# Attention on one core: the next batch's scores one head per slot, row maxima in two halves, value pieces in pairs

## What was changed

S runs one head in each of the 16 slots. The maxima are split, transposed, copied and sent by DMA in two halves of eight heads: the first half of batch `b+1` within step `b`, the second half at the start of step `b+1`, with `QS` rows 8 to 15 awaited only at slot 8. The pieces of values run two at a time, in odd slots. The projection of queries moves from slot 0 to 3 and its copy from slot 1 to 4; the projection of keys moves from slot 1 to 2 and its copy from slot 1 to 2; the second parts move from slot 3 to 6 (queries) and 5 (keys). The SyncE queue's order of parking, stacks and maxima is otherwise kept.

```diff
-            NP = sa("NP", [128, 2, 3, SH], BF16)
-            NR = sa("NR", [128, 2, SH])
-            MT = sa("MT", [3 * SH, 2, TP], BF16)
+            NP = sa("NP", [128, 2, 2, 3, SH // 2], BF16)
+            NR = sa("NR", [128, 2, SH // 2])
+            MT = [sa(f"MT{g}", [3 * SH // 2, 2, TP], BF16) for g in range(2)]
...
-            TWICE = (0, 1, 3, 5, 8, 9)
-            NEXT_SLOTS = SH - len(TWICE)
-            SLOT = {"queries": 0, "keys": 1, "values": 6, "variances": 10, "turn maxima": 11,
-                    "output": 15, "inverse 2": 0, "queries copied": 1, "keys copied": 1, "inverse 3": 3,
-                    "values copied": 6, "squares": 7, "inverse 0": 7, "rstd": 10, "maxima copied": 11,
-                    "inverse 1": 11, "scale 2": 2, "queries second": 3, "keys second": 3, "scale 3": 6,
-                    "scale 0": 8, "head norm": 10, "scale 1": 14, "residual": 15}
-
-            def coming(s):
-
-                first = s + sum(s > t for t in TWICE)
-                return range(first, first + (2 if s in TWICE else 1)) if s < NEXT_SLOTS else ()
+            SLOT = {"turn second half": 1, "queries": 3, "keys": 2, "values": 6, "variances": 10, "turn first half": 10,
+                    "output": 15, "inverse 2": 0, "queries copied": 4, "keys copied": 2, "inverse 3": 3, "second half copied": 1,
+                    "values copied": 6, "squares": 7, "inverse 0": 7, "rstd": 10, "first half copied": 11,
+                    "inverse 1": 12, "scale 2": 2, "queries second": 6, "keys second": 5, "scale 3": 6,
+                    "split first half": 8, "scale 0": 9, "head norm": 11, "scale 1": 14, "residual": 15}
+            HALF = SH // 2
...
-                def max_rows(t):
-                    sp.wait_ge(max_copied, t.n + 1)
+                def max_rows(t, g):
+                    sp.wait_ge(max_copied, t.n * 2 + (g + 1))
                     for s in range(3):
-                        sp.dma_start(QS[t.p][STACK + s:STACK + s + 1, :, :], MT[SH * s:SH * s + SH, :, :].rearrange("h j t -> h (j t)")).then_inc(max_rows_in, 16)
+                        sp.dma_start(QS[t.p][STACK + s:STACK + s + 1, HALF * g:HALF * g + HALF, :],
+                                     MT[g][HALF * s:HALF * s + HALF, :, :].rearrange("h j t -> h (j t)")).then_inc(max_rows_in[g], 16)
...
-                    max_rows(Signal(0, 0))
+                    max_rows(Signal(0, 0), 0)
 
                 def step(b, front, nxt, tail):
+                    max_rows(b, 1)
                     if front:
                         park(b.next(2))
                         stack(b.next(2), 0)
                     if nxt:
-                        max_rows(b.next(1))
+                        max_rows(b.next(1), 0)
                     if front:
                         stack(b.next(2), 1)
...
-                def turn_maxes(t):
-
-                    pe.wait_ge(v_copied, t.n + 1)
-                    wait_apart(pe, max_parts, t.n + 1, pe_passed)
+                def turn_maxes(t, g):
+
+                    if g == 0:
+                        pe.wait_ge(v_copied, t.n + 1)
+                    else:
+                        pe.wait_ge(max_copied, t.n * 2 + 1)
+                    wait_apart(pe, max_parts, t.n * 2 + (g + 1), pe_passed)
                     for j in range(2):
-                        tr = nc.tensor.transpose(bank_bf16(7)[0:3 * SH, TP * j:TP * j + TP], NP[:, j].rearrange("p s h -> p (s h)"), identb[:])
+                        tr = nc.tensor.transpose(bank_bf16(7)[0:3 * HALF, TP * j:TP * j + TP], NP[:, g, j].rearrange("p s h -> p (s h)"), identb[:])
                     tr.then_inc(max_turned, 1)
...
                 def scores_turned(t, s):
-                    if s == 0:
-                        pe.wait_ge(max_rows_in, t.n * 48 + 48)
+                    if s % HALF == 0:
+                        pe.wait_ge(max_rows_in[s // HALF], t.n * 48 + 48)
...
-                    project_v(Signal(0, 0))
+                        if n == GATES_AHEAD + 3:
+                            project_v(Signal(0, 0))
+                        if n == GATES_AHEAD + 4:
+                            pe.wait_ge(ones_made, 3)
+                            turn_maxes(Signal(0, 0), 0)
                     for s in range(2 * (GATES - GATES_AHEAD), SH):
                         scores(Signal(0, 0), s)
 
                     pe.wait_ge(gates_used, GATES)
-                    pe.wait_ge(ones_made, 3)
-                    turn_maxes(Signal(0, 0))
...
                 def step(b, front, nxt, tail):
                     for s in range(SH):
                         scores_turned(b, s)
                         if nxt:
-                            for head in coming(s)[0:1]:
-                                scores(b.next(1), head)
+                            scores(b.next(1), s)
+                        if s == SLOT["turn second half"]:
+                            turn_maxes(b, 1)
                         if s == SLOT["queries"] and front:
                             project_q(b.next(2))
                         if s == SLOT["keys"] and front:
...
                             project_v(b.next(1))
                         if s == SLOT["variances"] and tail:
                             head_variance(b.next(-1))
-                        if s == SLOT["turn maxima"] and nxt:
-                            turn_maxes(b.next(1))
+                        if s == SLOT["turn first half"] and nxt:
+                            turn_maxes(b.next(1), 0)
                         if s == SLOT["output"] and tail:
                             project_out(b.next(-1))
-                        if s >= 4:
-                            values(b, s // 4 - 1, s % 4)
-                        elif tail:
-                            values(b.next(-1), 3, s)
-                        if nxt:
-                            for head in coming(s)[1:]:
-                                scores(b.next(1), head)
+                        if s % 2:
+                            for piece in (s % 4 - 1, s % 4):
+                                if s >= 4:
+                                    values(b, s // 4 - 1, piece)
+                                elif tail:
+                                    values(b.next(-1), 3, piece)
...
-                def max_copy(t):
-                    act.wait_ge(max_turned, t.n + 1)
-                    after(act, max_rows_in, t.n * 48)
-                    nc.scalar.activation(MT[:].rearrange("h j t -> h (j t)"), bank_bf16(7)[0:3 * SH, 0:NTP], ACT.Copy).then_inc(max_copied, 1)
+                def max_copy(t, g):
+                    act.wait_ge(max_turned, t.n * 2 + (g + 1))
+                    after(act, max_rows_in[g], t.n * 48)
+                    nc.scalar.activation(MT[g][:].rearrange("h j t -> h (j t)"), bank_bf16(7)[0:3 * HALF, 0:NTP], ACT.Copy).then_inc(max_copied, 1)
...
-                        if s == SLOT["maxima copied"] and nxt:
-                            max_copy(b.next(1))
+                        if s == SLOT["first half copied"] and nxt:
+                            max_copy(b.next(1), 0)
+                        if s == SLOT["second half copied"]:
+                            max_copy(b, 1)
...
-                def split_max(t):
-                    vec.wait_ge(maxes_taken, t.n * 16 + 16)
-                    after(vec, max_turned, t.n)
-                    nm = NM[:].rearrange("p h j -> p j h")
-                    chain.at = t.n * 3
-                    chain.link(nc.vector.tensor_copy(NP[:, :, 0, :], nm))
-                    chain.link(nc.vector.tensor_tensor(NR[:], nm, NP[:, :, 0, :], ALU.subtract))
-                    chain.link(nc.vector.tensor_copy(NP[:, :, 1, :], NR[:]))
-                    nc.vector.tensor_tensor(NP[:, :, 2, :], NR[:], NP[:, :, 1, :], ALU.subtract).then_inc(max_parts, 1)
+                def split_max(t, g):
+                    vec.wait_ge(maxes_taken, t.n * 16 + HALF * (g + 1))
+                    after(vec, max_turned, t.n * 2 + (g - 1))
+                    nm = NM[:, HALF * g:HALF * g + HALF].rearrange("p h j -> p j h")
+                    part = NP[:, g]
+                    chain.at = t.n * 6 + 3 * g
+                    chain.link(nc.vector.tensor_copy(part[:, :, 0, :], nm))
+                    chain.link(nc.vector.tensor_tensor(NR[:], nm, part[:, :, 0, :], ALU.subtract))
+                    chain.link(nc.vector.tensor_copy(part[:, :, 1, :], NR[:]))
+                    nc.vector.tensor_tensor(part[:, :, 2, :], NR[:], part[:, :, 1, :], ALU.subtract).then_inc(max_parts, 1)
...
                 def step(b, front, nxt, tail):
                     for s in range(SH):
+                        if s == SLOT["split first half"] and nxt:
+                            split_max(b.next(1), 0)
                         if nxt:
-                            for head in coming(s):
-                                take_max(b.next(1), head)
+                            take_max(b.next(1), s)
```

(28 more changed lines are left out.)

## The program it belongs to

```python
def _L0_attn_ref(x, Wq, Wkv, Wout, bout, Wg, bg, lq1, lk1, lq2, lk2, ln_gamma, ln_beta):
    ...
    q = q.reshape(b, n, 2 * H, DH).transpose(0, 2, 1, 3) * scale
    k = k.reshape(b, n, 2 * H, DH).transpose(0, 2, 1, 3)
    v = v.reshape(b, n, H, 2 * DH).transpose(0, 2, 1, 3)
    dots = jnp.einsum('bhid,bhjd->bhij', q, k)
    attn = jax.nn.softmax(dots, axis=-1)
    lam = lam1 - lam2 + LAMBDA_INIT
    attn = attn.reshape(b, H, 2, n, n)
    attn = attn[:, :, 0] - lam * attn[:, :, 1]
    out = jnp.einsum('bhij,bhjd->bhid', attn, v)
    ...
    return out @ Wout + bout
```

## Baseline

| what | before |
| --- | --- |
| median of three executions | 756.55 us |
| the profiled execution | 756.89 us, span 755.1 us |
| busy share of the span: PE, DVE, ACT, POOL | 77%, 59%, 61%, 20% |
| attention's steps, first T to last T | about 97 to 437 us |
| one step in the middle, T of slot 0 to T of the next slot 0 | 205.69 to 227.46, 21.77 us |
| busy in that step: PE, DVE, ACT, POOL | 21.77, 14.38, 17.21, 6.01 us, granted clock 1.00 |
| maxima DMAs (line 609) | 3 a batch, issued in 1.79 us, 1.9 us from an issue to its landing |
| first T after the prologue | 96.86 us; the last stack DMAs issue at 90.64 for 1.80 us, the maxima's at 93.26 |

### One profiled run, no edit

The page is one execution under the profiler, slowest core; times in us unless marked ns, Lnnn a source line. Parts: engine busy times, 40 slices in busy tenths (PEclk is TensorE's granted clock), DMA queues, the critical chain, the costliest instruction groups (busy, mean ns, idle before and its releaser), DMA issues. The chain is left out here.

```text
span 755.1 us, 15470 instructions
## 1 busy us (share of the span) xinstructions
PE 578.5 (77%) x5079; PEld 341.6 (45%) x5079; DVE 441.8 (59%) x853; ACT 461.6 (61%) x965; POOL 151.6 (20%) x157
## 2 busy tenths in 40 slices
PE   4306789999999999999999955497007671579996
PEld 2304344445445545554454335286005440457774
DVE  1695555666677666666766226736946454654544
ACT  1767558777787778777877836256223233646553
POOL 0303053521232332113230302001500000500000
PEclk9758879999999999999999975659557886689998
DMA  7002724434445343443441001000020112000000
GB/s 123 0 0 59 194 64 107 110 105 129 105 106 125 102 109 91 120 125 95 117 119 51 2 1 26 0 1 1 14 62 27 49 45 53 5 4 13 12 14 15
DMA packets 63123, 47.15 MB, mean 62 GB/s; under 512 B 28583, under 2 KB 56690, under 8 KB 62962
## 3 DMA queue, kind: packets, MB, share of 16 engines
q1 hardware_dynamic: 61834, 46.20, 24.2%
q10 hardware_dynamic: 1256, 0.53, 0.4%
HBM read 30.59 MB, written 15.72 MB: 61 GB/s over the span
## 5 line engine op out<-in xcount | busy, mean ns | idle before, releaser
L910 DVE TENSOR_REDUCE NM<-PS 128x2 f32<-128x510 f32 x256 | 168.0, 685 | 77.0 <-PE PS L693 77.0
L829 ACT ACTIVATE EX<-PS 128x512 f32<-128x512 f32 x256 | 147.2, 593 | 61.5 <-PE PS L702 59.8
L702 PE MATMUL PS<-QS,KS 99*128 99x256 bf16 x512 | 100.2, 277 | 4.2 <-DMA QS<-MT 4.0
L693 PE MATMUL PS<-KS,QS 96*128 96x255 bf16 x512 | 99.4, 276 | 1.6 <-DVE NM L910 1.6
L717 PE MATMUL PS<-EX,V 128*32 128x256 f32 (+1 forms) x1024 | 81.6, 391 | 0.1
L717 PE MATMUL PS<-EX,ones 128*32 128x256 f32 (+1 forms) x1024 | 81.6, 391 | 0.0
L702 PEld LDWEIGHTS PS<-QS,KS 99*128 99x128 bf16 x512 | 36.7, 98 | 74.5 <-issue 52.7
L693 PEld LDWEIGHTS PS<-KS,QS 96*128 96x128 bf16 x512 | 42.1, 98 | 46.2 <-DVE NM L910 22.5
L1006 POOL TENSOR_TENSOR O<-AH 128x256 f32<-128x256 f32 x32 | 23.3, 727 | 161.7 <-DVE AH L930 161.0
L563 POOL TENSOR_TENSOR QR<-QR,QP 128x512 f32<-128x512 f32 x28 | 31.9, 1158 | 99.7 <-ACT QR L789 99.5
L1539 PE MATMUL PS<-AW,FL 128*128 128x128 f32 x32 | 8.0, 392 | 52.5 <-DMA FL<-flat_scratch 52.5
(11 more groups left out here) (293 smaller groups left out, 1111.6 us busy)
## 6 DMA issues: line engine op xcount, KB each, us to landing
parts_scratch<-QP SPq DMA_DIRECT2D x32, 384.0 KB, 3.0
QS<-parts_scratch SPq DMA_DIRECT2D x32, 192.0 KB, 3.1
KS<-parts_scratch SPq DMA_DIRECT2D x32, 192.0 KB, 3.3
QS<-parts_scratch SPq DMA_DIRECT2D x32, 128.0 KB, 3.1
KS<-parts_scratch SPq DMA_DIRECT2D x32, 128.0 KB, 3.2
QS<-parts_scratch SPq DMA_DIRECT2D x32, 64.0 KB, 3.0
KS<-parts_scratch SPq DMA_DIRECT2D x32, 64.0 KB, 3.0
WF<-k SPq DMA_DIRECT2D x2, 657.0 KB, 6.9
```

The lines of the kernel that those rows point to most:

```text
L693: mm = nc.tensor.matmul(PS[:, s % 2, NTP * j:NTP * j + NT], QS[t.p][0:STACK, s, TP * j:TP * j + TP], KS[t.p][0:STACK, s, 0:NT], start=True ...
L702: mm = nc.tensor.matmul(PS[:, 2 + s % 2, NTP * j:NTP * j + NTP], KS[t.p][:, ORDER[s], TP * j:TP * j + TP], QS[t.p][:, ORDER[s], :], start= ...
L829: nc.scalar.activation(EX[s // 4 % 2][:, s % 4].rearrange("p j t -> p (j t)"), PS[:, 2 + s % 2, :], ACT.Exp).then_inc(exps_ready, 1)
L910: nc.vector.tensor_reduce(NM[:, s, :], PS[:, s % 2, :].rearrange("p (j k) -> p j k", j=2)[:, :, 0:NT], AX.X, ALU.max, negate=True).then_in ...
```

## Timing with the edit

The kernel now needs 6.3% more time.

The changed kernel takes 804.6 us, median of four executions (803.65 to 806.92), against 757.15 us before (755.39 to 759.72): a ratio of 1.0628, 95% interval 1.0589 to 1.0667. It is slower, by 47 us.

What follows compares the result with a forecast made beforehand. A loop through the DMA queue was to bind: 14 steps at 23.0 us cost 17 us, at 25.7 with the clock's fall 55, less 5 to 6, giving 768 or 805 us. Predicted 795 us, range 755 to 815.

Steps and rivals of the forecast that it cites:

- a loop of waits through GpSimd and the DMA queue: Steps with stacks: from 19.2 us, hidden in 21.77, to 23.0 us; 14 such steps cost 17 us.
- the fall of TensorE's clock: After some 3 us idle, each step's first slots lengthen by up to 2.7 us; 14 steps at 25.7 us cost 55.
- the 805 us of that sum: Whole kernel with the clock's fall: 14 steps at 25.7 us cost 55 us, about 5 to 6 given back.
- The mis-sized term: In the loop, from GpSimd's start of splitting to the keys' park: 4.95 us.
- The 3.02 us of idleness: Kernel before: after it the same four matmuls took 1.71 us instead of 1.03, read as the granted clock having fallen.
- TensorE's own step: A step by work alone: 19.5 us; eight pairs save about 2.4 us, the extra transpose costs 0.2.
- The forecast gain of 5 to 6 us at the start and the end: The last two steps, without stacks, and the start give back about 5 to 6 us.
- The prediction's one way to a faster kernel: GpSimd starts under about 5 us, the loop stays hidden, steps run at 19.5 us: 720 us; chance of faster 0.17.

## Looking back

### Why the prediction was right

The time came out at 804.6 us, slower as forecast and within the range of 755 to 815. The mechanism was right in its main part: a loop of waits through GpSimd and the DMA queue, started late by the query copy, became longer than TensorE's own work. But the loop was forecast to cost 17 us and cost 40, and the fall of TensorE's clock was forecast to cost 38 us if it came in every step and cost 7 to 10. That the measured time stands next to the 805 us of that sum is luck: two wrong sizes cancel.

**The main cause.** The change moves the copy of the projected queries from slot 1 to slot 4 of a 16-slot step. GpSimd, which splits queries before keys, therefore starts 7.86 us after the step's first transposed scores instead of 4.07, and everything behind it moves back with it: ScalarE's second parts of the split, the squares of the heads' output, the writing of the split parts to DRAM (the park), their reading back as stacks, and the DMAs of the maxima, without which the next step's transposed scores cannot start. The chain no longer fits in a step. The step, which TensorE's own work used to fill in 21.77 us, becomes 25.7 us in the mean of the 14 steps with stacks. Letting GpSimd take the keys first, which are copied in slot 2, and nothing else, brought 28 us of the 47 back (776.8 us). One slot less for both projections and copies brought 16 more (760.3 us), the time of the kernel before within its uncertainty. No run moved the query copy back with GpSimd's order kept, so the shares of the place and of the order are known only together.

**The loop through the DMA queue: right, but 1.6 us too short.** The prediction added up, from the first transposed scores of one step to those of the next, GpSimd's start at 7.9 us, 4.95 to the keys' park, 3.3 to the stacks, 3.7 to issue them and 3.2 to the maxima's landing: 23.0 us. Measured in the changed kernel they are 7.86, 6.32, 3.30, 3.86 and 3.25, together 24.6 us, and the steps that run at the full clock take 24.64. The mis-sized term is the second. It was carried over from the kernel before, where GpSimd's two halves lie 0.36 us apart. In the changed kernel they lie 1.74 us apart. (They are the first and the last operations of the split, with ScalarE's second parts between them.) ScalarE's second part of the keys stands in its program at slot 5, and waits there 1.9 us for GpSimd; the second part of the queries stands behind it, and GpSimd waits for that. Two engines wait for each other in turn, and with ScalarE's wait taken away (second part made from other data) the kernel took 779.3 us: 25 us of the 47 hang on it.

**The clock: it does fall, but mostly elsewhere, and costs about a quarter of what was assumed, or less.** The prediction had TensorE idle for some 3 us at the end of each step, and a slow start of the next, up to 2.7 us. That happened once: TensorE stood 4.94 us before the second step, which began at the lower clock. From the third step on the end of a step has at most 0.5 us of waiting. The idle time lies in the middle, in three gaps of 1.0 to 1.3, 0.8 to 0.9 and 0.7 to 1.6 us before slots 8, 9 and 10, where TensorE waits for exponentials that ScalarE has not got to. In seven of the 14 steps the granted clock falls behind the second gap or in the third, from the 2.4 to the 1.2 GHz level, and the same four matmuls that took 1.03 us take 1.91. It is back by about slot 12. Such a step takes 25.9 to 26.3 us in the middle of the run, one without the fall 24.6 to 24.7. When matmuls that serve nothing else filled the gaps, the granted clock stayed at 1.00 there and the time fell from 804.6 to 798.1 us; in the two profiled executions the 14 steps differ by 10.1 us. So the term is 7 to 10 us and not 38. The 3.02 us of idleness from which the prediction had its sign was no sure one either: the same 3.02 us stand at the end of the changed kernel's attention, and the four matmuls behind them took 1.10 us there and not 1.71. The Trainium skill, in "TensorE: Matmul & The Clock Gate", section "A second HAM failure mode: psum-queue depth-cycling", describes a kernel whose TensorE idles briefly between groups of matmuls often enough for its clock to swing between the two levels; this trace agrees that frequent short gaps are enough, with its falls behind 1.26 and 0.81 us.

**What the prediction did not see: a second loop of the same length.** From a step's first transposed scores it runs over GpSimd's split and the sum of two parts of the heads' output that GpSimd makes behind it, the squares of that sum on ScalarE and the exponential behind them to slot 10's scores. That is 16.1 us, and TensorE's work from there to the end of the step is 8.0. With the stacks' DMAs left out, so that nothing blocks the maxima in the queue, and with the gaps filled so that the clock stays up, a step still took 24.1 us, and the kernel 783.9. With the stacks left out alone, 16 us of the 47 came back (788.8 us), not all of it. Two loops of 24.1 and 24.6 us hide each other: taking away what only one of them contains shows little. Both begin with the late copy of the queries.

**TensorE's own step.** The prediction took 19.5 us from pairs of value pieces that save 0.3 us each. A step of the repaired schedule (keys first, one slot earlier, the maxima in one DMA) takes 20.97 us, 0.42 of it waiting: 20.5 us of work. In place, one piece took 0.57 us from its start to the next scores in the kernel before, and two take 1.01 in the repaired one, which saves 0.13 (the prediction had 0.23 from durations that overlap their neighbours); the switch into fp32 work costs 0.31 - 0.22 = 0.09. That is 0.22 us a pair, 1.8 us a step. The Trainium skill, "TensorEngine Tiling (Array Packing)", section "Key Properties", says that changing the tiling mode drains the engine; the values run in tiles of 32 columns and the scores on the full array, and the 0.09 us agree with such a cost, without showing which of the two differences, tile or data type, causes it.

**The sum, term by term.** In the profiled executions the attention's transposed scores start at 96.87 us, as before (96.86), and the 14 steps with stacks take 359.5 us where they took 304.8. At 24.64 us a step they would take 40.2 us more than before: that is the loop, forecast at 17. The low clock adds 10.1, and 4.5 are left; in the kernel with the gaps filled they lie in the first four steps. The step after them, without stacks, gives back 1.7 us (18.70 instead of 20.41), and the rest of the program after the last values 3.0. Together that is 50 us, the difference of the two spans. The forecast gain of 5 to 6 us at the start and the end was 1.7 us: the first half of the maxima is ready early, at 88 us, but its DMAs stand behind the second batch's stacks in the queue, so nothing was gained at the start.

**The other side.** The prediction's one way to a faster kernel, at a chance of 0.17, was that GpSimd would start within 5 us and leave TensorE's work as the bound, at 720 us. It started at 7.86. With the schedule repaired the gain that the change was built for is there, but small: 749.1 us, 1.2% under the kernel before.

### What to carry to other kernels

When slots of a software pipeline are moved, follow each chain that leaves the main engine and comes back in the next step, and add up its length from the new place; busy shares say nothing about it, since here ScalarE was at 57%, GpSimd at 19% and the DMA engines at 23%. Look for pairs of rows that name each other as what ended their waits: here they came from a wrong order on two in-order engines, and the cheapest repair was to let the helper take first what is ready first (28 us). If removing one suspected cause returns only a part, suspect a second loop of nearly the same length and remove both before giving up on either.

### What the runs showed of the hardware

A DMA issued by ScalarE costs ScalarE its time: three issues of 4 KB each held the next exponential back 2.18 us, and moving them there from SyncE cost 17 us in one kernel and 22 in another. The Trainium skill, "DMA: Bandwidth & Descriptors", section "Issuing engines are not separate DMA queues", says that initiating on several engines only saves the time it takes to initiate, "which is usually small relative to the DMA itself"; here it was not small: 0.65 us an issue on ScalarE, against 1.9 us from issue to landing for the maxima's DMAs of the kernel before (8 KB each; the profile has no landing for those of 4 KB). And the cost goes mostly by the DMA and not by its rows: one DMA of 24 rows took 0.81 us to issue, three of eight rows 2.06. The one DMA in place of three brought 11 us (760.3 to 749.1 us).

The granted clock fell behind short gaps. In seven of the 14 steps of the changed kernel it fell behind gaps of 1.0 to 1.3 and 0.8 to 0.9 us, before the third gap or in it (in the step from 228.73 us at 242.2, between gaps that end at 241.57 and 244.77); the other seven had nearly the same gaps and kept the clock at 1.00. With ScalarE's wait for GpSimd taken away, one gap of 1.82 us a step was left, and the clock fell behind it in nine of 13 steps and not in the other four. What decides between steps with like gaps was not shown.
